# One-hots of destination rows by a product that spreads places, and new ends, in a graph layer on one core

## What was changed

The destination one-hots no longer come from VectorE. Places are loaded as a row per block (104 x 512), a product with one column of the identity, broadcast to 126 columns, spreads block m's row over 126 partitions, and ScalarE makes the one-hot as Relu(1 - (place - rank)^2) in two passes. The one-hots for the sums are made by VectorE straight into 42 fp32 columns per tile, and ScalarE's cast of them is gone. Around the loop, loads are reordered over the queues, gathers are issued earlier, the accumulator is zeroed by VectorE, the late directions are worked out in later steps, block 0's hidden layer moves a step forward, small products are added ahead of and behind the loop (`keep_warm`), the flags are read earlier, and ScalarE's queue stores the second half of the output.

```diff
             def copy_oht(m):
                 act.wait_ge(oht_turned, m + 1)
+                if m == 0:
+                    act.wait_ge(rank_ready, 1)
+                nc.scalar.activation(away[:], oht_ps, ACT.Square, bias=minus_rank[0:WK]).then_inc(away_ready, 1)
+                act.wait_ge(away_ready, m + 1)
                 if m >= 2:
                     act.wait_ge(rows_done, m - 1)
-                nc.scalar.copy(oht_r[m % 2][:], oht_ps).then_inc(oht_copied, 1)
+                nc.scalar.activation(oht_r[m % 2][:], away[:], ACT.Relu, bias=ones[0:WK], scale=-1.0).then_inc(oht_copied, 1)
...
-            def copy_one_hot(k):
-                act.wait_ge(oh_made, k + 1)
-                if k >= 2:
-                    act.wait_ge(node_done, k - 1)
-                nc.scalar.copy(ohs_r[k % 2][:], oh_r[k % OH][:, :, 0:WIN]).then_inc(ohs_ready, 1)
...
-            def one_hot(m):
-                nc.vector.tensor_tensor(oh_r[m % OH][:], rank[:].unsqueeze(1).to_broadcast([128, T, WK]),
-                                        place[:, T * m:T * m + T].unsqueeze(2).to_broadcast([128, T, WK]),
-                                        ALU.is_equal).then_inc(oh_made, 1)
+            def one_hot(k):
+                if k == 0:
+                    dve.wait_ge(place_ready, 2)
+                nc.vector.tensor_tensor(ohs_r[k % 2][:], rank[:].unsqueeze(1).to_broadcast([128, T, WIN]),
+                                        place[:, T * k:T * k + T].unsqueeze(2).to_broadcast([128, T, WIN]),
+                                        ALU.is_equal).then_inc(ohs_ready, 1)
...
+            dve.wait_ge(rows_loaded, 32)
+            link(nc.vector.tensor_copy(base_cf, base_ci))
+            nc.vector.tensor_scalar(place_r[:], dst_r, base_cf, None, ALU.subtract).then_inc(place_ready, 1)
...
+            nc.vector.memset(acc[:], 0.0).then_inc(acc_zeroed, 1)
+            dve.wait_ge(dst_loaded, 32)
+            link(nc.vector.tensor_copy(dst_f[:], dst_i[:]))
+            link(nc.vector.tensor_copy(base_f[:], base_i[:]))
+            nc.vector.tensor_tensor(place[:].rearrange("p (b t) -> p b t", t=T), dst_f[:].rearrange("p (b t) -> p b t", t=T),
+                                    base_f[:].unsqueeze(2).to_broadcast([128, NB, T]), ALU.subtract).then_inc(place_ready, 1)
...
                 if real(i - 2):
+                    one_hot(i - 2)
                     outputs(i - 2)
-                if real(i + 5) and i + 5 >= 2:
-                    one_hot(i + 5)
-
-                for step, at_step in enumerate((-3, -2, 0, 1, 2, 3, 4, 5)):
+                for step, at_step in enumerate((-1, 0, 2, 3, 4, 5, 6, 7)):
...
-            def turn_one_hot(m):
-                pe.wait_ge(oh_made, m + 1)
+            def spread_places(m):
+                if m == 0:
+                    pe.wait_ge(place_ready, 1)
+                    pe.wait_ge(setup_step, 2)
                 if m >= 1:
                     pe.wait_ge(oht_copied, m)
                 if m >= 7:
                     pe.wait_ge(acc_done, m - 6)
-                for t in range(T):
-                    last = nc.tensor.transpose(oht_ps[:, TE * t:TE * t + TE], oh_r[m % OH][:, t, :], ident_h[:])
-                last.then_inc(oht_turned, 1)
+                nc.tensor.matmul(oht_ps, ident_h[0:NB, m:m + 1].to_broadcast([NB, WK]), place_r[:], start=True, stop=True
+                                 ).then_inc(oht_turned, 1)
...
+            def keep_warm(n):
+                for _ in range(n):
+                    nc.tensor.matmul(ps[:, 0, 0:128], ident[:], ident[:], start=True, stop=True)
...
+                if i == -2:
+                    pe.wait_ge(weights_ready, 4)
+                    pe.wait_ge(misfits_ready, 1)
+                    pe.wait_ge(consts_ready, 3)
+                    hidden(0)
+                    first_layer(0)
                 if real(i + 4):
-                    turn_one_hot(i + 4)
+                    spread_places(i + 4)
                 if i == -4:
                     misfits_of_all()
+                    keep_warm(12)
...
+                if i == -3:
+                    keep_warm(8)
...
+                if i == NB + 1:
+                    keep_warm(8)
+                if i == NB + 2:
+                    keep_warm(4)
...
 # SyncE's queue ahead of the loop
-            sp.dma_start(xt_s, xp.rearrange("(p m) c -> p m c", p=P)).then_inc(xt_loaded, 16)
             sp.dma_start(src_i[:, 0:TA], src_t[:, 0:TA]).then_inc(src_loaded, 16)
+            sp.dma_start(vt[:, 0:TA, :], vec_t[:, 0:TA, :]).then_inc(vect_loaded, 16)
             load_super(0)
...
-            store_super(0)
             sp.wait_ge(bases_loaded, 16)
             sp.wait_ge(x_stored, 64)
             load_window(0)
+            load_window(1)
+            store_super(0)
             sp.wait_ge(emb_zeroed, 3)
             load_emb(0)
-            load_window(1)
             load_emb(1)
+            sp.dma_start(vt[:, TA:TILES, :], vec_t[:, TA:TILES, :]).then_inc(vect_loaded, 16)
+            sp.dma_start(src_i[:, TA:TILES], src_t[:, TA:TILES]).then_inc(src_loaded, 16)
+            sp.dma_start(dst_i[:], dst_t).then_inc(dst_loaded, 16)
+            sp.dma_start(base_i[:], base_t).then_inc(dst_loaded, 16)
             load_window(2)
             load_emb(2)
-            sp.dma_start(vt[:, TA:TILES, :], vec_t[:, TA:TILES, :]).then_inc(vect_loaded, 16)
-            sp.dma_start(src_i[:, TA:TILES], src_t[:, TA:TILES]).then_inc(src_loaded, 16)
 # GpSimd ahead of the loop
+            pool.wait_ge(src_loaded, 16)
+            gather(0, 0, T)
             for n in range(3):
                 nc.gpsimd.memset(emb_r[n][:], 0.0).then_inc(emb_zeroed, 1)
-            pool.wait_ge(src_loaded, 16)
-            gather(0, 0, T)
             rest_of_emb(0, 0)
-            gather(1, 0, 1)
+            gather(1, 0, 2)
             rest_of_emb(0, 1)
-            gather(1, 1, T)
+            gather(1, 2, T)
+            gather(2, 0, 2)
 # ScalarE behind the loop
+            first, end = HALVES[1]
+            act.wait_ge(y_ready, 2)
+            act.dma_start(out.rearrange("(p m) d -> p m d", p=P)[:, first:end, :], yn[0:P, first:end, :]).then_inc(stored, 16)
```

More of the change, by code:

```diff
@@ L25 @@
 WK = PARTS * WIN
-OH = 10
 P = 125
@@ L38, with program @@
 EPS = 1e-5
-def program(nc, xp, xt, src_t, dst_t, base_t, bases_row, emb, vec_t, wgt, w1, w2a, w2b, out):
+def program(nc, xp, xt, src_t, dst_t, base_t, dst_rows, base_col, bases_row, emb, vec_t, wgt, w1, w2a, w2b, out):
     ctx = ExitStack()
@@ L61, in program @@
         iota = sb("iota", [128, P])
-        rank_i = sb("rank_i", [128, PARTS, WIN], I32)
-        rank = sb("rank", [128, WK], BF16)
+        rank_i = sb("rank_i", [128, WIN], I32)
+        rank = sb("rank", [128, WIN])
+        minus_rank = sb("minus_rank", [128, 1])
+        rank_sum = sb("rank_sum", [128, 1])
+        of_rank = sb("of_rank", [128, WK])
         strip_sum = sb("strip_sum", [128, D])
@@ L76, in program @@
         bases = sb("bases", [1, NB], I32)
-        place = sb("place", [128, TILES], BF16)
+        place = sb("place", [128, TILES])
+        place_r = sb("place_r", [NB, BE], BF16)
         wgt_s = sb("wgt_s", [128, TILES])
@@ L88, in program @@
         window_r = [sb(f"window{n}", [WK, D], BF16) for n in range(3)]
-        oh_r = [sb(f"oh{n}", [128, T, WK], BF16) for n in range(OH)]
+        away = sb("away", [WK, BE], BF16)
         oht_r = [sb(f"oht{n}", [WK, BE], BF16) for n in range(2)]
@@ L130, in program @@
         tmp_t = early(128, TILES)
-        place_f = early(128, TILES)
-        bad = early(128, TILES)
+        bad = early(NB, BE)
+        dst_r = early(NB, BE).bitcast(I32)
+        base_ci = early(NB, 1).bitcast(I32)
+        base_cf = early(NB, 1)
         w1_s = early(96, 2 * 128).rearrange("p (n c) -> p n c", n=2)
@@ L154, in program @@
         node_ps = ps[:, 6, 0:WIN]
-        oht_ps = ps[0:WK, 6, :].bitcast(BF16)[:, 0:BE]
+        oht_ps = ps[0:WK, 6, :]
         e_ps = ps[:, 7, :].rearrange("p (t g c) -> p t g c", t=T, g=4)
@@ L161, in program @@
         dst_loaded = sem("dst_loaded")
+        rows_loaded = sem("rows_loaded")
         bases_loaded = sem("bases_loaded")
@@ L182, in program @@
         place_ready = sem("place_ready")
+        rank_ready = sem("rank_ready")
         r4_ready = sem("r4_ready")
@@ L193, in program @@
         emb_zeroed = sem("emb_zeroed")
-        oh_made = sem("oh_made")
+        away_ready = sem("away_ready")
         oht_turned = sem("oht_turned")
@@ L310, in _ @@
                     load_emb(i + 3)
-            for n, (first, end) in enumerate(HALVES):
-                sp.wait_ge(y_ready, n + 1)
-                sp.dma_start(out.rearrange("(p m) d -> p m d", p=P)[:, first:end, :], yn[0:P, first:end, :]).then_inc(stored, 16)
+            sp.wait_ge(y_ready, 1)
+            first, end = HALVES[0]
+            sp.dma_start(out.rearrange("(p m) d -> p m d", p=P)[:, first:end, :], yn[0:P, first:end, :]).then_inc(stored, 16)
             sp.wait_ge(stored, 32)
```

(77 more changed lines are left out.)

## The program it belongs to

```python
xs, xd = (x[edge_src], x[edge_dst])
s1 = jnp.concatenate([xs[:, :8], xd[:, :8]], axis=1)
v1 = jnp.concatenate([xs[:, 8:].reshape(E, 8, 3), xd[:, 8:].reshape(E, 8, 3)], axis=1)
w = _mlp(emb, fc1_w1, fc1_w2)                 # per edge, relu in between
...
s_t = a1 * (jnp.einsum('eu,euw->ew', s1, Wss) + jnp.einsum('eu,euw->ew', vdot1, Wvv))
...
w2 = _mlp(emb, fc2_w1, fc2_w2)
...
edge_out = jnp.concatenate([jnp.tanh(scal), (vecs * jnp.tanh(gates)[:, :, None]).reshape(E, 24)], axis=1)
edge_out = edge_out * norm[:, None]
return jax.ops.segment_sum(edge_out, edge_dst, num_segments=num_nodes)
...
x = _layernorm(x + _L0_gnn_ref(...), axis=-1)
```

## The kernel as it stood

| what | value |
|---|---|
| median of 3 runs | 919.97 us (919.31 to 920.57) |
| the profiled execution | 918.13 us, span 916.3 us |
| busy, TensorE products (PE) | 821.8 us, 90% |
| busy, weight loads (PEld) | 367.5 us, 40% |
| busy, VectorE (DVE) | 733.8 us, 80% |
| busy, ScalarE (ACT) | 389.7 us, 43% |
| busy, GpSimd (POOL) | 590.8 us, 64% |
| mean granted TensorE clock | 0.986 of full speed |
| chain that ended last | PE 72%, DVE 16%, issue 3% of the span |

### One profiled run, no edit

The page is one execution under the profiler, slowest core; times in us unless marked ns, Lnnn a source line. Parts: engine busy times, 40 slices in busy tenths (PEclk is TensorE's granted clock), DMA queues, the critical chain, the costliest instruction groups (busy, mean ns, idle before and its releaser), DMA issues.

```text
span 916.3 us, 17114 instructions
## 1 busy us (share of the span) xinstructions
PE 821.8 (90%) x5234; PEld 367.5 (40%) x5234; DVE 733.8 (80%) x1512; ACT 389.7 (43%) x967; POOL 590.8 (64%) x864
## 2 busy tenths in 40 slices
PE   0377999999998999999999999999999999999993
PEld 0133444444443444444444444444444444444431
DVE  7156988888887888888888888888888887888883
ACT  2123444444444444444444444444444444444431
POOL 6466766676767666776667766766676667766400
PEclk9998999999999999999999999999999999999996
DMA  4210111111111111111111111111111011110000
GB/s 105 76 32 16 38 22 21 31 22 40 22 34 21 35 23 34 23 38 20 21 33 39 22 22 32 21 37 24 32 23 36 20 30 24 33 22 21 20 1 19
DMA packets 44023, 27.12 MB, mean 30 GB/s; under 512 B 22012, under 2 KB 42509, under 8 KB 43930
## 3 DMA queue, kind: packets, MB, share of 16 engines
q1 hardware_dynamic: 30186, 18.80, 7.7%
q0 software_dynamic: 13312, 6.84, 5.0%
q10 hardware_dynamic: 432, 0.36, 0.2%
HBM read 21.77 MB, written 4.20 MB: 28 GB/s over the span
## 4 chain that ended last, share of the span: by engine, by line
PE 72%; DVE 16%; issue 3%; another core or an unknown queue 1%; POOL 1%; DMA 0%; DVEq 0%; ACT 0%; POOLq 0%; ACTq 0%
PE ps L814 38%; PE ps L856 16%; DVE p_s L636 11%; PE ps L788 4%; PE ps L826 3%; PE ps L781 2%; PE ps L847 2%; PE ps L848 2%; PE ps L797 2%; DVE z_s L666 2%; PE ps L836 1%; PE ps L806 1%; DMA xs<-in_xp,src_i 0%; POOL xs L326 0%
## 5 line engine op out<-in xcount | busy, mean ns | idle before, releaser
L326 POOL DMA_INDIRECT xs<-in_xp,src_i x416 | 399.8, 961 | 115.6 <-issue 96.8
L814 PE MATMUL ps<-p_s,rep_m 128*128 128x512 f32 x832 | 388.4, 610 | 27.1 <-DVE p_s L636 18.0
L636 DVE TENSOR_TENSOR p_s<-ps,h 128x1024 f32<-128x1024 f32 x208 | 244.9, 1219 | 134.9 <-PE ps L856 114.7
L666 DVE TENSOR_TENSOR z_s<-ps,h 128x512 f32<-128x512 f32 (+1 forms) x312 | 250.7, 857 | 5.4 <-PE ps L814 4.4
L814 PEld LDWEIGHTS ps<-p_s,rep_m 128*128 128x128 f32 x832 | 151.3, 192 | 202.9 <-issue 155.9
L368 POOL TENSOR_TENSOR along<-fe,r 128x192 f32<-128x192 f32 x104 | 54.1, 520 | 159.9 <-issue 147.8
L442 ACT COPY f<-ps 128x512 f32<-128x512 f32 x104 | 60.8, 585 | 173.6 <-PE ps L788 112.2
L856 PE MATMUL ps<-f,w_f 32*128 32x512 f32 x832 | 120.5, 649 | 1.5 <-DVE z_s L666 1.5
L797 PE MATMUL ps<-z_s,w_z 128*32 128x512 f32 x832 | 108.7, 594 | 0.0
L430 ACT ACTIVATE eo_all<-gsc 128x64 f32<-128x64 f32 x104 | 26.7, 256 | 189.2 <-DVE gsc L685 122.2
L448 ACT COPY u<-ps 128x512 f32<-128x512 f32 x104 | 60.9, 585 | 72.2 <-PE ps L797 63.1
(11 more groups left out here) (99 smaller groups left out, 724.2 us busy)
## 6 DMA issues: line engine op xcount, KB each, us to landing
emb<-e_dram SPq DMA_DIRECT2D x312, 30.0 KB
xs<-in_xp,src_i POOLq DMA_INDIRECT x416
e_dram<-e_part SPq DMA_DIRECT2D x8, 360.0 KB
e_in<-in_emb SPq DMA_DIRECT2D x8, 240.0 KB
window<-x_dram SPq DMA_DIRECT2D x104, 7.9 KB
x_dram<-eo_all SPq DMA_DIRECT2D x3, 195.3 KB
eo_all<-in_vec_t SPq DMA_DIRECT2D x1, 528.0 KB, 4.9
xt_n<-in_xt SPq DMA_DIRECT2D x1, 400.0 KB
```

Of the source, the lines that this page charges most:

```text
L326: nc.gpsimd.indirect_dma_start(xs_r[n][:, t, :], None, xp, bass.IndirectOffsetOnAxis(src_i[:, m * T + t:m * T + t + 1], axis=0)).then_inc( ...
L636: nc.vector.tensor_tensor(p_s[:, a:a + 2, :], ps[:, a:a + 2, :], h1, ALU.mult).then_inc(p_done, 1)
L666: nc.vector.tensor_tensor(z_s[:, a:b, :], ps[:, a:b, :], h2, ALU.mult).then_inc(z_done, 1)
L814: last = nc.tensor.matmul(ps[:, g, :], rep_m[:].rearrange("p j c -> p (j c)"), p_s[:, g, :], start=True, stop=True)
```

## Timing with the edit

New time over old: 1.0132, so slower.

The kernel became slower: 932.64 us (931.1 to 934.07, 6 runs) against 920.27 us (919.07 to 921.59, 6 runs), a ratio of 1.0132 (95% interval 1.0118 to 1.0147). The profiled execution took 930.91 us with a span of 929.0 us, 12.7 us over the span of before.

A forecast was written before the change was run, and what follows sets the result against it. The prediction took the loop to be bound by TensorE's order of work, with one VectorE product (p_s) between two of its stages. Its terms, -9 us at the start, -3 at the end and +3 in the loop, gave 911 us, range 898 to 921.

The forecast's parts named there:

- The way in which the time could end slower: In the loop: later Relu moves z_s sum, turn and replication 0.2 us every step, +21 us, 929 us; slower: 0.13.
- the ends: Ahead of and behind the loop: first replication near 38, -9 us; warm-up products, earlier flag reads, second store queue, -3 us.
- the new one-hots: In the loop: VectorE's shorter one-hot and TensorE's one product for four transposes were both to save nothing.
- the size of the shift: ScalarE's second pass in each step: hidden Relu about 0.65 us later, sum over z_s some 0.2 us later.
- The term of 3 us: Loop cost of the second pass: 0.03 us on each of 104 steps, weight loading's 0.34 us wait taking up most.
- VectorE's shorter one-hot: VectorE's work in each loop step: it waits there anyway, so the shorter operation saves nothing.

## Afterwards

### Why the prediction was wrong

**The main cause.** The kernel became 1.3% slower because ScalarE's second pass over the one-hots stands ahead of the hidden layer's Relus. With that pass moved behind these Relus (and the one-hots' PSUM bank free after the first pass), all else as in the changed kernel, the time was 896.08 us, 0.980 of the kernel before instead of 1.013; with the pass left out it was 0.979. In the kernel before, a second pass of plain copying, with nothing else changed, cost 9.4 us of 915.

**What was right.** The place was: the second pass pushes back the first hidden Relu, this one the sum over z_s (the product that closes the second layer of the block before), and behind that on TensorE come the turn and the replication of p_s (VectorE's product of the first layer with the hidden layer). The way in which the time could end slower was named too: 0.2 us on every step, +21 us, with 12 us won at the ends, 929 us. Measured were 932.64, but that the two are near is luck: the late Relu cost some 31 us, the ends gave 3.9, and the new one-hots, which the forecast had at nothing, gave 15.

**The step that failed first: the size of the shift.** The prediction let the hidden Relu come 0.65 us later and the sum over z_s 0.2 us; weight loading, which had stood 0.34 us for p_s behind it, was to take up most of that, so that 0.03 us a step were left, 3 us in all. Against the start of the first layer's products the Relu came 0.87 us later (0.05 before, 0.92 after, medians over 96 steps), the sum over z_s 0.38 (1.17 and 1.55) and the turn 0.41 (2.14 and 2.55): more than the 0.34. The wait for p_s did take up most of it, 46.9 us in all before and 15.0 after, some 0.3 us a step. What was left made a step 0.12 us longer (8.08 to 8.20), 12.0 us from the fourth replication on. The 0.65 and the 0.2 are what two plain copies cost: with the copy made in two passes in the kernel before, the Relu came 0.67 us later and the sum 0.19. The Square and the Relu took 692 and 722 ns where a copy took 592.

The term of 3 us held the late Relu against the wait in the kernel before. In the changed kernel there is less of that wait to use up: with the Relu behind, weight loading stood 24.6 us for p_s instead of 46.9. There the late Relu costs 0.31 us a step (7.89 to 8.20), some 31 us (1.0132 less 0.9797, of 915 us; an estimate, since the changed kernel was not run on that chip). In the kernel before, a late p_s had left room that was not TensorE's own.

**The step behind it: what made p_s late.** The prediction took TensorE's order of work, with VectorE's product in it, as the bound, and did not ask what holds that product. With one of four gathers per block left out, the kernel before took 870.44 us, 4.8% less, a step 7.63 us instead of 8.08, and weight loading stood 10.5 us for p_s instead of 46.9. So GpSimd, busy 64% and left out of the sum, held the loop 0.45 us a step above TensorE's own order. In the trace of the kernel before p_s began 0.48 us after the first layer's products had ended by the profile, 2.09 us after the start of the last gather; with that gather earlier it began 0.07 us after their end. ScalarE's copy of the rows at the destinations, GpSimd's work on the directions, four gathers and the next copy of rows make a circle: the copy at 503.59, the directions at 503.99, the starts of the gathers from 505.80 to 509.59, the next copy at 511.64, a step after the first. The directions wait for the copy in the program, the gathers stand behind them in GpSimd's order, and the next copy came late after its products, 2.05 us after the start of the last gather. The busy share shows none of it.

The Trainium skill, "Perfetto Trace Analysis", section "Summary: the profiler window per engine type", says that the profile's end of a matmul is an estimate, that the time in which its semaphore update spreads is not shown, and that a row of GpSimd's DMA ends when the descriptors are made, with the data's movement unseen. The trace agrees: the gather's row of 0.94 us had ended 1.15 us before p_s began, and no row explains the 0.48 us.

**VectorE's shorter one-hot.** That it saves nothing held: with the old 0.68 us operation put back as spare work the kernel took 892.38 us, no more than without. Yet the new one-hots as a whole, put at nothing, are worth 15 us once the order is mended: 896.08 us, against 911.13 for the new ends with the old one-hots. There p_s starts 1.43 instead of 1.63 us behind the first layer, and weight loading stands 24.6 us for it instead of 47.1. What of them gives this (four transposes fewer, ScalarE's cast gone, or only a shift of the gathers against the first layer) was not taken apart and stays open.

**The ends.** What the change does ahead of and behind the loop (loads, earlier gathers and directions, warm-up products, stores) was put at -12 us, 9 at the start and 3 at the end; measured alone, with the old one-hots, it gave 3.9 us (911.13 against 915.06). Of the 9 us at the start, 4.7 showed at the first replication (42.11 instead of 46.79 us, where 38 was forecast). They were gone by the fourth: ScalarE's copy (L448, L463) in the third step waited 8.92 us before and 11.74 us after, until 74.50 and 77.06 us, for something that the profile calls remote. In the program that copy waits for the sum over z_s alone, which had ended at 68.01 and 66.43 us by the profile, while GpSimd issued gather after gather. With one gather per block left out the same wait was 5.59 and 2.85 us, which points to the gathers here too; more is not shown. At the end the last product took 1.55 us instead of 2.89, as forecast, but from the last replication to the end of the span only 1.3 us were won, not 3: the loop's last steps and the normalization, which the change leaves alone, fill most of that stretch.

### What to carry to other kernels

Before extra work is put on an engine with time to spare, look at what stands behind it in that engine's order, and who waits for that; here one pass moved behind two others changed the time by 3%. A wait seen in front of an operation is room for no more than its length, and only while its cause stays: price the delay by the operations that will run, not by the one that they replace (0.87 us were measured where 0.65 had been worked out), and ask what makes the wait. An engine at 64% can hold back the loop when its work closes a circle with the others; leaving out one of its operations shows it at once.

### What the runs showed of the hardware that was not expected

In the kernel before, signals of some of TensorE's finished products reached VectorE and ScalarE late, at a time that went with the gathers of GpSimd. In 87 of 96 steps p_s began 2.0 to 2.3 us after the start of the last gather (501.60 to 503.69 in the step shown), and in 58 of 96 it began 1.6 to 1.7 us behind the first layer's start. With one gather fewer it began 1.21 us behind it in nearly every step. In the step shown the copy of the rows (L461) started at 503.59, though the products that it waits for (L826) had ended at 502.14. Not every signal is late while a gather's row runs:

```profile
500.36 0.94 POOL L326 DMA_INDIRECT xs<-in_xp,src_i  x1 [0.30 <-issue]
500.52 0.60 PE L788 MATMUL ps<-ident,fe 128*128 128x128 f32 x4
...
501.16 0.58 ACT L442 COPY f<-ps 128x512 f32<-128x512 f32 x1 [1.71 <-issue]
...
501.89 0.25 PE L826 MATMUL ps<-window,oht 126*128 126x32 bf16 x4
```

Here ScalarE's copy started 0.04 us after the end of the products that it waits for, with a gather's row under way. The packets of the gathers' queue, in the same trace, run from 1.64 to 2.09 us after the start of a gather (medians), so the late signals fall at about the time at which the last gather's data have landed. What holds them back is not shown by these runs; that the gathers do it is.
